# Row maxima reduced straight into the tile to transpose, m rows on ScalarE, sums of VectorE over six steps

## The edit

- The maxima are reduced twice, straight into the two halves of the tile to transpose; the scaling moves into the mask, which now has one set of factors per pair of heads.
- The product that spreads the m rows goes from VectorE (one of 128x512) to ScalarE (four of 128x128).
- The eight sum pieces, two in each of steps 3 to 6 (one ahead of the late maxima, one after), go one each to steps 2 to 5 and two each to 6 and 7, all after the late maxima and the side work.
- In blocks 29 to 31 the denominators come in step 2 and their reciprocals in step 4, instead of 1 and 3.

```diff
+PIECES_AT = {2: (0,), 3: (1,), 4: (2,), 5: (3,), 6: (4, 5), 7: (6, 7)}
+def den_step(u):
+    return 2 if u > NU - NQ else 1
 def side_item(K):
-    if k == 1:
+    if k == den_step(u):
         return ("den", u - 1) if u else None
# ScalarE
+                elif kind == "mrow":
+                    u = it_[1]
+                    n, qb = divmod(u, NQ)
+                    act.wait_ge(mx_full, g + 1)
+                    for t in range(TPQ):
+                        q0 = QW * qb + P * t
+                        last = nc.scalar.mul(BQ[:, q0:q0 + P], bank[:, 0:P], qmask[:, n, qb, t:t + 1])
+                    last.then_inc(mx_free[g % MXB], 1)
# VectorE
-                nc.vector.reduce_max(mx1[:, :, :], mx2[:, u % 2, :, :, :], AX.X).then_inc(mx1_done, 1)
-                dve.wait_ge(mx1_done, u + 1)
                 if u:
                     await_item(dve, NUMBER[("mrow", u - 1)])
-                nc.vector.tensor_tensor(nmx[:, :].rearrange("p (o h r) -> p o h r", o=2, h=2)[:, :, :, 0:TPQ],
-                                        bcast(mx1[:, :, :], 1, 2), bcast(bcast(negs[:, u // NQ, :], 2, TPQ), 1, 2),
-                                        ALU.mult).then_inc(nm_done, 1)
+                for copy in range(2):
+                    rows = nmx[:, 64 * copy:64 * copy + 64].rearrange("p (h r) -> p h r", h=2)[:, :, 0:TPQ]
+                    last = nc.vector.reduce_max(rows, mx2[:, u % 2, :, :, :], AX.X)
+                last.then_inc(nm_done, 1)
-                elif kind == "mrow":
-                    u = it_[1]
-                    q0 = QW * (u % NQ)
-                    dve.wait_ge(mx_full, g + 1)
-                    nc.vector.tensor_tensor(BQ[:, q0:q0 + QW].rearrange("p (t q) -> p t q", t=TPQ),
-                                            bcast(bank[:, 0:P], 1, TPQ), bcast(qmask[:, u % NQ, :], 2, P),
-                                            ALU.mult).then_inc(mx_free[g % MXB], 1)
-                if k == 3 and u:
+                if k == den_step(u) + 2 and u:
                     reciprocals(u - 1)
-                if 3 <= k < 7:
-                    sum_piece(u, 2 * (k - 3))
                 if late_pair(K) is not None:
                     maxima(late_pair(K))
                 if side_item(K):
                     item(side_item(K))
                 if k == 5 and u + 1 < NU:
                     maxima_done(u + 1)
-                if 3 <= k < 7:
-                    sum_piece(u, 2 * (k - 3) + 1)
+                for i in PIECES_AT.get(k, ()):
+                    sum_piece(u, i)
# constants: the scaling in the mask
+    qm = np.repeat(qm[:, :, None], NP, axis=2)
+    for row in range(4):
+        qm[row, 0:TPQ] *= (-D_UNIT / M_UNIT * per_pair[:, row % 2])[None, :, None, None]
+    c["qmask"] = qm.reshape(P, NP, NQ, TPQ)
```

More of the change, by code:

```diff
@@ L211, in build @@
         qscale = sb("qscale", [P, NP], F32)
-        negs = sb("negs", [P, NP, 2], F32)
-        qmask = sb("qmask", [P, NQ, TPQ], F32)
+        qmask = sb("qmask", [P, NP, NQ, TPQ], F32)
         mx2 = sb("mx2", [P, 2, 2, TPQ, 4], F32)
-        mx1 = sb("mx1", [P, 2, TPQ], F32)
         nmx = sb("nmx", [P, P], F32)
@@ L308, in build @@
         hi_done = sem("hi_done")
-        mx1_done, nm_done = sem("mx1_done"), sem("nm_done")
+        nm_done = sem("nm_done")
         qk_done, exp_done, pv_done, pv_evac = (sem(n) for n in ("qk_done", "exp_done", "pv_done", "pv_evac"))
@@ L319, in build @@
         LD0 = 11
-        NCONST = 9
+        NCONST = 8
         block = ctx.enter_context(nc.Block())
@@ L345, in _ @@
                 sp.dma_start(dst[:, :], io[name]).then_inc(ldc, 16)
-            for dst, name in ((relu_w, "relu_w"), (negs, "negs"), (qmask, "qmask")):
-                sp.dma_start(dst[:, :, :], io[name]).then_inc(ldc, 16)
+            for dst, name in ((relu_w[:, :, :], "relu_w"), (qmask[:, :, :, :], "qmask")):
+                sp.dma_start(dst, io[name]).then_inc(ldc, 16)
             def load_tables(n):
@@ L1408, in constants @@
     qm[:, 10:13] = 1.0
-    c["qmask"] = qm.reshape(P, NQ, TPQ)
     per_pair = slopes.reshape(NP, 2)
+    qm = np.repeat(qm[:, :, None], NP, axis=2)
+    for row in range(4):
+        qm[row, 0:TPQ] *= (-D_UNIT / M_UNIT * per_pair[:, row % 2])[None, :, None, None]
+    c["qmask"] = qm.reshape(P, NP, NQ, TPQ)
     c["qscale"] = np.repeat((0.125 / D_UNIT / per_pair).T, D1, axis=0).astype(np.float32)
-    c["negs"] = np.tile((-per_pair * D_UNIT / M_UNIT).astype(np.float32), (P, 1, 1))
     dg = np.zeros((H1, D1, 2, 2, P))
```

## The program it belongs to

```python
x = x + attn0(layernorm(x)); x = x + ffn0(layernorm(x))       # windowed attention, experts
def attn1(x):                                                 # 16 heads of 64, 2048 x 2048 scores
    xn = layer_norm(x, ln_gamma, ln_beta)
    q, k, v = heads(xn @ Wq), heads(xn @ Wk), heads(xn @ Wv)
    att = q @ k.T / 8 + slope[h] * -abs(i - j)
    return softmax(att) @ v @ Wo                              # heads joined ahead of Wo
x = x + attn1(layernorm(x)); x = x + ffn1(layernorm(x))       # gated, int8 weights
```

## Where the time went without the edit

| | |
|---|---|
| median of 3 runs | 1642.51 us (1642.09 to 1644.34) |
| the profiled execution, its span | 1641.92 us, 1640.1 us |
| PE busy | 1409.4 us (86%) |
| DVE (VectorE) busy | 1278.2 us (78%) |
| POOL (GpSimd) busy | 1061.2 us (65%) |
| ACT (ScalarE) busy | 707.1 us (43%) |
| the chain that ended last | PE 43%, DVE 33%, POOL 7%, issue 3%, ACT 2% |

### Profiler output for the unedited kernel

The page is one execution under the profiler, slowest core; times in us unless marked ns, Lnnn a source line. Parts: engine busy times, 40 slices in busy tenths (PEclk is TensorE's granted clock), DMA queues, the critical chain, the costliest instruction groups (busy, mean ns, idle before and its releaser), DMA issues.

```text
span 1640.1 us, 31496 instructions
## 1 busy us (share of the span) xinstructions
PE 1409.4 (86%) x11928; PEld 603.7 (37%) x11944; DVE 1278.2 (78%) x2975; ACT 707.1 (43%) x898; POOL 1061.2 (65%) x526
## 2 busy tenths in 40 slices
PE   3577743699999999999999999999999999999866
PEld 2566641233333333333333333333333333333224
DVE  7888877788788888888888888888878878777525
ACT  5223233255445444544454445444544544444423
POOL 5566420067777777777777777777777777777760
PEclk9777776599999999999999999999999999999978
DMA  3000000000000000000000000000000000000000
GB/s 98 1 0 0 23 29 0 1 1 8 8 8 17 8 8 15 15 8 8 16 8 8 8 16 8 8 8 16 8 8 8 16 8 8 8 8 8 15 14 26
DMA packets 37669, 19.96 MB, mean 12 GB/s; under 512 B 27553, under 2 KB 32545, under 8 KB 37409
## 3 DMA queue, kind: packets, MB, share of 16 engines
q1 hardware_dynamic: 37536, 18.16, 4.4%
HBM read 16.84 MB, written 1.18 MB: 11 GB/s over the span
## 4 chain that ended last, share of the span: by engine, by line
PE 43%; DVE 33%; POOL 7%; issue 3%; ACT 2%; POOLq 0%; DVEq 0%
PE ps L677 15%; DVE junk L1086 14%; DVE arena L1142 10%; POOL accP L1286 6%; PE ps L566 5%; PE ps L653 3%; PE ps L659 3%; PE ps L656 3%; PE ps L636 3%; PE ps L604 2%; DVE nmx L1099 2%; PE ps L611 2%; PE ps L582 2%; PE ps L591 1%; DVE arena L1113 1%
## 5 line engine op out<-in xcount | busy, mean ns | idle before, releaser
L1086 DVE CUSTOM_DVE_ANT_0 junk<-ps,dist 128x512 f16<-128x512 f32 x1024 | 663.6, 687 | 219.8 <-PE ps L566 218.1
L1286 POOL TENSOR_TENSOR accP<-accP,big 128x1024 f32<-128x1024 f32 x320 | 753.6, 2355 | 75.9 <-ACT big L858 39.5
L858 ACT ACTIVATE big<-ps 128x1024 f32<-128x1024 f32 x512 | 496.6, 1022 | 636.5 <-PE ps L659 467.0
L679 PE MATMUL ps<-big,arena 128*64 128x512 f32 x1024 | 490.5, 602 | 0.0
L677 PE MATMUL ps<-big,arena 128*64 128x512 f32 x1024 | 490.4, 602 | 0.0
L1282 POOL TENSOR_TENSOR accP<-big 128x1024 f32<-128x1024 f32 x32 | 75.1, 2348 | 347.7 <-ACT big L858 347.7
L1142 DVE TENSOR_REDUCE arena<-big 128x128 f32<-128x512 f32 x256 | 267.5, 1047 | 0.0
L566 PE MATMUL ps<-arena 64*128 64x512 f16 x1024 | 202.9, 391 | 53.9 <-DVE mx L1086 52.4
L677 PEld LDWEIGHTS ps<-big,arena 128*64 128x64 f32 x1024 | 131.4, 137 | 213.7 <-issue 169.0
L653 PE MATMUL ps<-arena 64*128 64x512 f16 x1024 | 195.2, 378 | 0.0
L659 PE MATMUL ps<-arena 64*128 64x512 f16 x1024 | 194.8, 377 | 0.0
(11 more groups left out here) (172 smaller groups left out, 1730.6 us busy)
## 6 DMA issues: line engine op xcount, KB each, us to landing
rec_b<-rec_row SPq DMA_DIRECT2D x62, 128.0 KB, 2.9
BK<-in_bk SPq DMA_DIRECT2D x32, 52.0 KB
big<-in_w SPq DMA_DIRECT2D x1, 1536.0 KB, 6.1
diag<-in_diag SPq DMA_DIRECT2D x8, 128.0 KB
out<-x SPq DMA_DIRECT2D x4, 256.0 KB, 2.3
dist<-in_dist SPq DMA_DIRECT2D x1, 992.0 KB, 5.0
den_c<-den_sb SPq DMA_DIRECT2D x62, 2.0 KB, 2.0
rec_row<-rec_c SPq DMA_DIRECT2D x62, 2.0 KB, 1.8
```

Of the source, the lines that this page charges most:

```text
L679: nc.tensor.matmul(PV[64:128, :], V1[:, a, J, 64:128], PS[:, place(s), 1, :], start=J == 0, stop=J == NT - 1).then_inc(pv_done, 1)
L858: nc.scalar.activation(PS[:, place(s), :, :], ps[:, b:b + 2, :], ACT.Exp).then_inc(exp_done, 1)
L1086: nc.vector.tensor_tensor_reduce(out=junk[:, g % MXB, :], in0=ps[:, 5 + g % MXB, :], in1=dist[:, c0:c0 + 512], scale=1.0, scalar=-3.0e38, ...
L1286: nc.gpsimd.tensor_tensor(accP[:, u % 2, :, :], accP[:, u % 2, :, :], PS[:, place(s), :, :], ALU.add).then_inc(sum_pool, 1)
```

## Measured

The edit saved 2.7% of the run time.

| | before | after |
|---|---|---|
| median | 1642.3 us (4 runs) | 1598.54 us (4 runs, 1597.44 to 1599.08) |
| ratio | | 0.9733, 95% interval 0.9717 to 0.975 |
| the profiled execution's span | 1640.1 us | 1595.6 us |

A forecast was written before the change was run, and what follows sets the result against it. The prediction took TensorE mostly, and VectorE in steps 3 to 6, as the bound, with GpSimd next; 1.3 us times 32 blocks, 42 us, off 1642.5 us gave 1600.5, said as 1600 us, 1584 to 1622 us 8 times in 10.

The forecast's parts named there:

- TensorE's stop of 1.3 us per block: TensorE waiting for VectorE ahead of its next maxima, 32.6 us in 1,000 us; claimed to nearly vanish with some shorter stops.
- GpSimd is the next limit: GpSimd's almost unbroken additions in each block: a block can lose only about 1.3 us before TensorE waits for GpSimd.
- The last pair escapes by the later denominators: In the last pair of heads, the later denominators were claimed to avoid the GpSimd limit of about 1.3 us per block.
- The sum: The forecast's arithmetic over all blocks: 1.3 us times 32 blocks, 42 us, taken from 1642.5 us, giving 1600.5 us.
- The slack of 1.3 us ahead of the denominators: Gap between GpSimd's last addition, ending at 917.15 us, and the denominators' start at 918.47 us, taken as each block's possible loss.
- The sums now stand where VectorE idles: All eight sums, 1.05 us each, come after the late maxima, where VectorE was said to idle during TensorE's values and biases.
- The scaling takes 1.13 us: VectorE's scaling of 16 elements, mean 1.13 us against 0.18 us for the reduction beside it; counted among work removed per block.
- ScalarE is idle most of the time: ScalarE was said to have room for four short m-row products, with the m rows needed only one step later.
- The way to be slower: Last two sums end late in step 7, delaying ScalarE's next exponential; TensorE stops over 1.7 us per block: about 1655 us; slower 0.07.

## Looking back

### Why the prediction was right, and where its steps were not

**The main cause.** The time came from VectorE's scaling of the row maxima, an instruction with two operands in SBUF that waited inside itself for GpSimd's additions: with only the maxima reduced straight into the tile to transpose, the kernel took 1616.65 us, 26.0 us less than before. A scaling that does not wait took 0.17 us, no more than the second reduction that replaced it (0.18 us), so what was won is the wait. The m-row product moved to ScalarE alone won 9.2 us, both together 35.9 us (1607.61 us). The later denominators in the last pair won about 10.5 us more. The spread of the sums, on top of these two parts, won nothing: 1609.2 us with it, 1607.61 us without, both with the denominators of the last pair in their old step.

**TensorE's stop of 1.3 us per block nearly vanishes: right.** Its waits for VectorE ahead of the maxima fell from 32.6 to 2.2 us between 500 and 1500 us. The 1.3 us are a mean of unlike blocks, from 0.35 us in those whose scaling did not wait to 2.3 us in those whose scaling waited longest.

**GpSimd is the next limit, at about 1.3 us per block: right, and shown twice.** A pair of heads became 4.9 us shorter, 1.2 us per block, while the waits ahead of the denominators rose from 1.4 to 17.3 us. With the denominators one step later in all blocks these waits nearly vanished from the inner pairs (0.2 us from 500 to 1400 us, where they had been 16.4 us) and the kernel took 1583.81 us.

**The last pair escapes by the later denominators: right in kind, mis-sized.** The sum gave the last pair 1.3 us per block like all others, 5.2 us; it won 9.1 us. With its denominators back in step 1 the kernel took 1609.2 us against 1598.54 us: TensorE then waited 3.0, 2.8 and 4.3 us for GpSimd in three of its blocks, and ran at a granted clock of 0.59 and 0.50 for some microseconds after the first and the last of these stops. The slack of 1.3 us ahead of the denominators was read from one inner block; in the last pair of the kernel before there was none, as TensorE already waited there for GpSimd, 0.2, 1.2 and 1.2 us in three blocks. The inner pairs won less than the sum gave them (seven times 4.9 us, 34.5 us, against 28 times 1.3 us, 36.4 us). So that the forecast of 1600 us came within 2 us of 1598.54 us is partly luck: the two errors point in opposite ways.

**The sums now stand where VectorE idles: the step that failed.** The prediction named the sums between the maxima as what makes VectorE late, and counted their move as part of what ends the stops. Alone the move won 9.5 us and left the stops at 29.8 us of 32.6: steps 5 to 7, which also hold the scaling, the m-row product and the output addition, had almost no idle time of VectorE left in the block whose chain was followed, and the move put five pieces there instead of four. How those 9.5 us were won stays open. The scaling itself came to wait longer there, 1.39 us in the mean after 1.13 us.

**The scaling takes 1.13 us, far above the reduction's 0.18 us: right, but without the reason.** It was taken as a price. It took 0.17 or 0.18 us in 11 of 32 blocks, and in the other 21, where it took up to 2.3 us, it ended within 0.1 us of the end of a GpSimd addition. The Trainium skill, page "SBUF — State Buffer", section "SBUF: two separate sides", says that VectorE and GpSimd hold a shared pair of ports exclusively for a whole instruction, which concerns, among others, VectorE's operations with two SBUF inputs. The traces agree: the reductions, with one input, kept 0.18 us and 1.05 us beside the same additions. That the wait is for a port no run here shows by itself.

**ScalarE is idle most of the time: right.** The four products that spread the m rows take 1.15 us there per block. That moving them alone won 9.2 us, and not 32 times 0.6 us, has this much shown for it: the stops for VectorE stayed at 26.7 us, the scaling still took 1.07 us in the mean, and the waits ahead of the denominators rose from 1.4 to 5.7 us. How the missing part divides among these stays open.

**The way to be slower did not come about.** The sums' end in step 7 did not hold up the next block to any extent that shows in the total: with the maxima reduced directly and the m rows on ScalarE, the kernel took 1609.2 us with the moved sums and 1607.61 us without, a difference within the spread of their runs.

### What to carry to other kernels

A tiny instruction whose time varies from block to block (0.17 to 2.3 us for 16 elements) may be waiting inside itself; set its end beside what the other engines end at that moment, and take it off the path (here its factor went into a mask) before moving larger work about. When a stop is taken away, look for the chain that arrives next: here GpSimd's chain of 31.5 us in each block capped the win at 1.2 us per block, and moving its consumer one step later gave about another 15 us. Work moved into idle time helps only if that step has idle time; read it step by step, not as an average.

### What the runs showed of the hardware

- VectorE's product of two small SBUF operands ended with GpSimd's running addition in 21 of 32 blocks (up to 2.31 us instead of 0.17 to 0.18 us), while reductions of one SBUF operand (0.17 to 0.19 us, and 1.00 to 1.11 us for the larger ones) and a product of a PSUM and an SBUF operand (0.67 to 0.69 us) kept their times in all blocks.
- With the denominators of the last pair back in their old step, TensorE stood still for 3.0 and 4.3 us, and then its granted clock was 0.59 in the mean over 4.0 us and 0.50 over 4.7 us, the lower of its two levels (1.2 GHz) for much or all of the stretch. The value products then took 1.06 us instead of 0.59 us. After a stop of 2.8 us between these two, and one of 2.65 us in the kernel after, the clock stayed at 1.00 and the products at 0.59 us. So a stop can cost more than its own length, and need not:

```profile
1427.93 0.59 PE L681 MATMUL ps<-big,arena 128*64 128x512 f32 x1
...
1434.57 1.37 PE L608 MATMUL ps<-accP,ones 128*64 128x512 f32 x4 [3.02 <-POOL accP L1277]
1435.72 1.06 PE L681 MATMUL ps<-big,arena 128*64 128x512 f32 x1
```
